# Order of a global attention and of the blocks of two pipelined layer stacks

**Profile.** The page is one execution under the profiler, slowest core; times in us unless marked ns, Lnnn a source line. Parts: engine busy times, 40 slices in busy tenths (PEclk is TensorE's granted clock), DMA queues, the critical chain, the costliest instruction groups (busy, mean ns, idle before and its releaser), DMA issues. The chain is left out here.

```text
span 906.6 us, 36834 instructions; the slowest of 8 cores (894.6 to 906.6 us)
## 1 busy us (share of the span) xinstructions
PE 800.1 (88%) x14802; PEld 573.4 (63%) x14802; DVE 679.4 (75%) x1238; ACT 652.1 (72%) x1342; POOL 667.6 (74%) x1031
## 2 busy tenths in 40 slices
PE   5699999999999989999878957998899889899885
PEld 2377777777777767667653234666666666666664
DVE  5788898899889989989642065887788788788752
ACT  4588788788788788788746725767787678777762
POOL 4988889888878989988411047888888788788740
PEclk9878888888888999999988958999999999999996
DMA  8744244425435436232107001234325343252110
GB/s 249 213 137 130 72 127 125 127 64 149 130 87 154 122 87 172 78 80 60 50 1 234 1 1 48 72 88 120 103 72 148 85 123 97 72 148 67 48 50 9
DMA packets 56058, 90.70 MB, mean 100 GB/s; under 512 B 10064, under 2 KB 17232, under 8 KB 55888
## 3 DMA queue, kind: packets, MB, share of 16 engines
q1 hardware_dynamic: 55888, 88.34, 35.4%
HBM read 34.63 MB, written 9.63 MB: 49 GB/s over the span
## 5 line engine op out<-in xcount | busy, mean ns | idle before, releaser
L1259 POOL TENSOR_TENSOR rot<-t 128x512 f32<-128x512 f32 x168 | 213.6, 1273 | 52.4 <-DVE t L1062 50.2
L1298 POOL TENSOR_TENSOR qkn<-rot,rn 128x512 f32<-128x512 f32 x168 | 173.2, 1042 | 3.8 <-POOL rn L1280 0.2
L840 ACT ACTIVATE sq<-duo 128x512 f32<-128x512 f32 x168 | 100.8, 601 | 61.5 <-PE duo L549 59.9
L1061 DVE TENSOR_TENSOR t<-duo,table 128x512 f32<-128x512 f32 x168 | 115.0, 685 | 33.5 <-ACT sq L840 24.9
L581 PE MATMUL duo<-ident,qkn 128*128 128x128 f32 x672 | 107.5, 291 | 12.2 <-POOL qkn L1298 9.7
L547 PE MATMUL duo<-w_pair,in_hi 128*128 128x512 f16 x252 | 104.0, 413 | 14.7 <-DVE t L1062 8.4
L1062 DVE TENSOR_TENSOR t<-duo,table 128x512 f32<-128x512 f32 x168 | 114.1, 679 | 0.0
L581 PEld LDWEIGHTS duo<-ident,qkn 128*128 128x128 f32 x672 | 81.0, 150 | 39.1 <-issue 19.3
L548 PE MATMUL duo<-w_pair,in_hi 128*128 128x512 f16 x252 | 103.8, 412 | 1.3 <-issue 1.3
L549 PE MATMUL duo<-w_pair,in_lo 128*128 128x512 f16 x252 | 103.7, 412 | 0.0
L1068 DVE TENSOR_REDUCE n<-sq 128x16 f32<-128x1024 f32 x84 | 101.8, 1212 | 1.7 <-ACT sq L840 1.0
(11 more groups left out here) (158 smaller groups left out, 1648.3 us busy)
## 6 DMA issues: line engine op xcount, KB each, us to landing
arena<-arena SPq DMA_DIRECT2D x252, 128.0 KB
arena<-arena SPq DMA_DIRECT2D x168, 64.0 KB
w_stage<-in_wqkv SPq DMA_DIRECT2D x36, 256.0 KB, 5.2
w_split<-w_pair SPq DMA_DIRECT2D x36, 256.0 KB, 3.8
w_pair<-w_split SPq DMA_DIRECT2D x36, 256.0 KB, 3.7
lw<-in_layer_w SPq DMA_DIRECT2D x24, 256.0 KB, 4.0
lw<-in_layer_w SPq DMA_DIRECT2D x24, 170.5 KB, 4.5
lw<-in_layer_w SPq DMA_DIRECT2D x12, 192.0 KB, 5.3
```

Source lines behind the costliest of these rows:

```text
L1061: dve.tensor_tensor(t1[:, b, :].rearrange("p (h d) -> p h d", d=DH), src, cos, ALU.mult)
L1259: pool.tensor_tensor(rot[:, c, :], t1[:, c % 2, :], t2[:, c % 2, :], ALU.add).then_inc(pool_add, 1)
L1298: pool.tensor_tensor(qkn[:, c, :].rearrange("p (h d) -> p h d", d=DH), rot[:, c, :].rearrange("p (h d) -> p h d", d=DH), rn[:, c, :].unsqu ...
```

**Starting point.**

| | before |
|---|---|
| median of 3 runs | 903.06 us |
| the profiled execution's own time | 908.36 us |
| its span on the slowest core (core 4) | 906.6 us |
| spans of the eight cores | 894.6 to 906.6 us |
| busy: TensorE / VectorE / ScalarE / GpSimd | 88% / 75% / 72% / 74% |
| first stack, global attention, second stack | to about 477 us, to about 521 us, to the end |

**Reference program.**

```python
x = x + 0.5 * ffn(layernorm(x))          # the stack of 6 layers
x = x + attn(layernorm(x))               # the global attention
x = x + 0.5 * ffn(layernorm(x))          # the same stack again
# ffn, for each of 6 layers:
#   x = local_attention(shift_tokens(x)) + x    16 heads of 64, windows of 32 tokens, l2-normed q and k, rotary
#   x = gelu_mlp(shift_tokens(x)) + x           layer norm, 128 -> 2 x 341 -> 128
def attn(x):                             # 16 heads of 8
    q, k, v = proj(Wq), proj(Wk), proj(Wv)
    w = sigmoid(einsum('bhqd,bhkd->bhqk', q, k) * SCALE)
    w = w / (w.sum(axis=-1, keepdims=True) + EPS)
    return einsum('bhqk,bhkd->bhqd', w, v) @ Wo.T
```

**Patch.** In the global attention the tensor engine starts the scores as soon as the first group's keys and queries are split; the projections of the other groups follow after units 1, 4 and 7. ScalarE loads the table of the sigmoid at the head of the stage and does only the first two roundings and the sigmoids; the other roundings, the copy of the values and the collecting move to VectorE. In both stacks blocks change places on four engines. No block of the stacks is added or dropped. The whole diff of the global attention:

```diff
@@ -1407,8 +1411,8 @@
         vaug = oT[:, :, :, :].rearrange("p a n t -> p (a n t)").rearrange("p (t h c) -> p t h c", t=TILES[0], h=GH)
         sig = w_stage[:, 0:8 * OWN].rearrange("p (a b t) -> p a b t", a=4, b=2)
         g_pe_q, g_act_hi, g_dve_st = sem("g_pe_q"), sem("g_act_hi"), sem("g_dve_st")
-        g_pe_v, g_act_v, g_pe_s, g_act_sig = sem("g_pe_v"), sem("g_act_v"), sem("g_pe_s"), sem("g_act_sig")
-        g_pe_o, g_act_o, g_zero = sem("g_pe_o"), sem("g_act_o"), sem("g_zero")
+        g_pe_v, g_dve_v, g_pe_s, g_act_sig = sem("g_pe_v"), sem("g_dve_v"), sem("g_pe_s"), sem("g_act_sig")
+        g_pe_o, g_dve_o, g_zero, g_dve_hi = sem("g_pe_o"), sem("g_dve_o"), sem("g_zero"), sem("g_dve_hi")
 
         def global_attention():
             hi16 = qkn[:, :, :].rearrange("p c d -> p (c d)").bitcast(F16).rearrange("p (a t) -> p a t", a=4)
@@ -1427,7 +1431,7 @@
 
 
 
-            LATER = {1: (4, 5), 5: (6, 7)}
+            LATER = {1: (2, 3), 4: (4, 5), 7: (6, 7)}
 
             COLLECTED = {PER_GROUP * (g + 1) + 6 - 2 * k: (g, k) for g in range(GROUPS - 1) for k in range(2)}
 
@@ -1457,7 +1461,7 @@
 
                         g, k = divmod(j, 2)
                         if j == 2:
-                            pe.wait_ge(g_act_v, 1)
+                            pe.wait_ge(g_dve_v, 1)
                         elif j >= 4:
                             pe.wait_ge(g_dve_st, j - 1)
                         if k == 0:
@@ -1487,10 +1491,10 @@
                     def apply(u):
 
                         g, t, _ = unit(u)
-                        pe.wait_ge(g_act_v, 1)
+                        pe.wait_ge(g_dve_v, 1)
                         pe.wait_ge(g_act_sig, u + 2)
                         if t == 0 and g >= 2:
-                            pe.wait_ge(g_act_o, g - 1)
+                            pe.wait_ge(g_dve_o, g - 1)
                         for i in range(HPG):
                             last = pe.matmul(ps[4 + g % 2][32 * i:32 * i + 32, 0:OWN], vaug[:, t, HPG * g + i, :],
                                              sig[:, (u + i // 2) % 4, i % 2, :], start=t == 0, stop=t == TILES[0] - 1,
@@ -1501,7 +1505,7 @@
                     def combine(g, k):
 
                         pe.wait_ge(g_dve_st, 8)
-                        pe.wait_ge(g_act_o, g + 1)
+                        pe.wait_ge(g_dve_o, g + 1)
                         pe.matmul(ps[6 + k][:, 0:OWN], sel[:, k, g, :], og[:, g, :], start=g == 0,
                                   stop=g == GROUPS - 1).then_inc(g_pe_nd, 1)
 
@@ -1510,8 +1514,6 @@
                     project(0)
                     project(1)
                     value()
-                    project(2)
-                    project(3)
                     for u in range(UNITS):
                         score(u)
                         for j in LATER.get(u, ()):
@@ -1529,22 +1531,12 @@
                     def high(j):
                         k = j % 2
                         act.wait_ge(g_pe_q, j + 1)
-                        if j >= 4:
-                            act.wait_ge(g_dve_st, j - 3)
                         act.activation(hi16[:, j % 4, 0:width[k]], bank(j)[:, 0:width[k]], ACT.Copy).then_inc(g_act_hi, 1)
 
-                    def collect(g):
-                        act.wait_ge(g_pe_o, PER_GROUP * (g + 1))
-                        act.activation(og[:, g, :], ps[4 + g % 2][:, 0:OWN], ACT.Copy).then_inc(g_act_o, 1)
+                    act.preload_act_table_set(TABLE_SIGMOID)
 
                     high(0)
                     high(1)
-                    act.wait_ge(g_ones, 1)
-                    act.wait_ge(g_pe_v, 1)
-                    act.activation(vaug[:, :, :, 0:GD], ps[6][:, :].rearrange("p (t h d) -> p t h d", t=TILES[0], h=GH),
-                                   ACT.Copy).then_inc(g_act_v, 1)
-                    high(2)
-                    high(3)
                     for u in range(UNITS):
                         g, t, h = unit(u)
                         act.wait_ge(g_pe_s, u + 1)
@@ -1552,18 +1544,16 @@
                             act.wait_ge(g_pe_o, u - 3)
                         act.activation(sig[:, u % 4, :, :], duo[h][:, :].rearrange("p (j t) -> p j t", j=2)[:, :, 0:OWN],
                                        ACT.Sigmoid, scale=GD ** -0.5).then_inc(g_act_sig, 1)
-                        for j in LATER.get(u, ()):
-                            high(j)
-                        if u > 2 and u % PER_GROUP == 2:
-                            collect(u // PER_GROUP - 1)
-                    collect(GROUPS - 1)
 
                 @block.vector
                 def _(dve):
                     def split(j):
 
                         g, k = divmod(j, 2)
-                        dve.wait_ge(g_act_hi, j + 1)
+                        if j < 2:
+                            dve.wait_ge(g_act_hi, j + 1)
+                        else:
+                            dve.wait_ge(g_dve_hi, j - 1)
                         if k == 1:
                             dve.scalar_tensor_tensor(q_st[:, g, :], hi16[:, j % 4, 0:OWN], slot[:, 0:1], bank(j)[:, 0:OWN],
                                                      ALU.mult, ALU.add).then_inc(g_dve_st, 1)
@@ -1571,14 +1561,31 @@
                             dve.scalar_tensor_tensor(k_st[:, g, :], hi16[:, j % 4, 0:SEQ], slot[:, 1:2], bank(j)[:, :],
                                                      ALU.mult, ALU.add).then_inc(g_dve_st, 1)
 
+                    def high(j):
+                        k = j % 2
+                        dve.wait_ge(g_pe_q, j + 1)
+                        if j >= 4:
+                            dve.wait_ge(g_dve_st, j - 3)
+                        dve.tensor_copy(hi16[:, j % 4, 0:width[k]], bank(j)[:, 0:width[k]]).then_inc(g_dve_hi, 1)
+
+                    def collect(g):
+                        dve.wait_ge(g_pe_o, PER_GROUP * (g + 1))
+                        dve.tensor_copy(og[:, g, :], ps[4 + g % 2][:, 0:OWN]).then_inc(g_dve_o, 1)
+
                     dve.wait_ge(g_loaded, 64)
-                    for j in range(4):
+                    split(0)
+                    split(1)
+                    dve.wait_ge(g_ones, 1)
+                    dve.wait_ge(g_pe_v, 1)
+                    dve.tensor_copy(vaug[:, :, :, 0:GD], ps[6][:, :].rearrange("p (t h d) -> p t h d", t=TILES[0], h=GH)).then_inc(g_dve_v, 1)
+                    for j in range(2, 8):
+                        high(j)
                         split(j)
                     dve.tensor_scalar(other_r, resid[:, SHIFT:SEQ], side[:, 1:2], None, ALU.mult).then_inc(g_own, 1)
                     dve.wait_ge(g_own, 1)
                     dve.scalar_tensor_tensor(resid2[:, :], resid[:, 0:OWN], side[:, 0:1], other_r, ALU.mult, ALU.add).then_inc(g_own, 1)
-                    for j in range(4, 8):
-                        split(j)
+                    for g in range(GROUPS):
+                        collect(g)
 
         stack(0)
         global_attention()
```

The order of VectorE and GpSimd in the stacks (before `else`: the first stack; behind it: the second):

```diff
@@ -1178,16 +1182,15 @@
                 for t in STEPS:
                     if n == TILES[0]:
                         if in_stack(t + 1):
-                            add_mask(t + 1, 0)
-                            row_max(t + 1, 0)
-                            add_mask(t + 1, 1)
                             row_max(t + 1, 1)
+                        if in_stack(t - 1):
+                            z_add(t - 1)
                         if in_stack(t + 3):
                             rotary(t + 3, 0)
                         if in_stack(t):
                             resid1(t)
-                        if in_stack(t - 1):
-                            z_add(t - 1)
+                        if in_stack(t - 3):
+                            z_scale(t - 3)
                         if in_stack(t + 2):
                             split_next(t + 2)
                         if in_stack(t + 1):
@@ -1201,9 +1204,6 @@
                             f_scale(t)
                         if in_stack(t + 1):
                             scale_out(t + 1, 0)
-                        if in_stack(t - 3):
-                            z_scale(t - 3)
-                        if in_stack(t + 1):
                             scale_out(t + 1, 1)
                         if in_stack(t + 3):
                             rotary(t + 3, 2)
@@ -1215,15 +1215,18 @@
                             rotary(t + 3, 3)
                         if in_stack(t):
                             resid2(t)
-                        if in_stack(t + 1):
-                            scale_weights(t + 1)
                         if in_stack(t + 3):
                             norm2(t + 3, 1)
+                        if in_stack(t + 2):
+                            add_mask(t + 2, 0)
+                            row_max(t + 2, 0)
+                            add_mask(t + 2, 1)
+                        if in_stack(t + 1):
+                            scale_weights(t + 1)
                     else:
                         if in_stack(t - 2):
```

(105 more changed lines are left out.)

16 lines of the change are left out of this document (2 added, 14 removed).

**Predicted.** It took a full TensorE to bound the first stack, a loop of waits the second, and TensorE the attention after the change. 903 minus 3, 3 and 2 gave about 895 us, between 883 and 906.

**Outcome.** New time over old: 0.9741, so faster.

| | before | after |
|---|---|---|
| median | 903.65 us (4 runs) | 879.49 us (877.9 to 881.71, 4 runs) |
| ratio, 95% interval | 1 | 0.9741 (0.9709 to 0.9774) |
| profiled execution, spans of the eight cores | 894.6 to 906.6 us | 868.5 to 877.1 us |
| first stack | 465.8 us | 458.6 us |
| global attention | 45.8 us | 42.2 us |

The three stages are worked out from the trace of each of the eight cores, and the median core is given: from the start to the first projection matmul of the attention, from there to the start of its last combining matmul, and from there to the end.

What follows compares the result with a forecast made beforehand.

Steps and rivals of the forecast that it cites:

- Second stack: Second stack: the next layer's table fills GpSimd's 0.64 us wait per tile for ScalarE's exponential; 8 us at best, 3 taken.
- The other side: Stacks: moved sums or a later first-stack stage lengthen each tile about 0.3 us, 12 us over 42 tiles, about 912; slower 0.17.
- First stack: First stack: TensorE is full, only the unthrottled part has some 7 us in 100 idle; 0 to 4 us gained, 2 taken.
- Attention: Global attention: sigmoids start some 4 us earlier, ScalarE gives up 4 to 8 us, TensorE becomes the limit; 3 us taken.
- The range: Whole kernel: between 883 and 906 us; chances 0.68 faster by over 0.3%, 0.15 within 0.3%, 0.17 slower.

**Why the prediction was right or wrong.**

The prediction was 895 us (883 to 906), made of 2 us for the first stack, 3 for the second and 3 for the attention. The kernel takes 879.5 us. The direction was right; the two stacks were mis-sized, and in the second the wrong wait was named.

**The main cause.** More than half of the gain, 14.7 us by the traces, lies in the second stack, whose tile is paced by a loop through GpSimd's order. In it GpSimd waited about 1 us in most tiles (0.96 in the one shown) between its first two adds, for VectorE's product of the second projection. TensorE now makes that projection ahead of the fourth turn of queries and keys, and ScalarE squares it ahead of the fourth store. With only these two moves undone, the stage went from 370.7 back to 382.2 us, the tile from 17.80 to 18.55, and the kernel from 879.5 to 891.2. It is needed, but not enough by itself: the two moves alone in the old kernel shortened the steady tile to 17.91 us and the stage by 3.7 us only, and the kernel took 901.8 us. There the last tile stayed at 18.5 us, and 20 of the 32 slow tiles had a stretch of the lower TensorE clock, against 7 before. With the sums moved ahead of the second residual and the late half of TensorE's step reordered as well, the stage lost 10.8 us and the kernel took 895.3.

**Second stack: 3 us, by GpSimd's wait of 0.64 us for ScalarE's exponential, which the next layer's table would fill.** This is the step that failed. The prediction was right that the tile is a loop of waits that an order can shorten, and it chose the wrong wait. With the table put back where it stood, the tile stayed at 17.78 us and the stage at 369.9: the table fills a wait ahead of the first add there, about as long as the one it leaves (that kernel's 885.7 us is not told apart from 879.5). The wait that mattered was as visible in the page before, over both stacks, as 52.4 us of idle time ahead of GpSimd's adds, 50.2 of them for VectorE's product:

```profile
L1259 POOL TENSOR_TENSOR rot<-t 128x512 f32<-128x512 f32 x168 | 213.6, 1273 | 52.4 <-DVE t L1062 50.2
```

In the second stack alone the two waits were close, 16.0 us for the product and 15.1 for the exponential between 570 and 830 us on core 0, so the size of the wait did not tell them apart; undoing each move did.

**The other side: the sums, moved ahead of the second residual, lengthen each tile by 0.3 us.** The opposite holds. With the sums put back, the tile stayed at 17.79 us and the last tile went from 14.4 to 18.2; the move wins about 3 us of the stage, in one tile. VectorE has room for them there: ahead of the scaling of the outputs it waits 14.1 us for TensorE in 14 waits, between 570 and 830 us on core 0 of the kernel after. The first stack's tiles did not get longer either.

**First stack: TensorE is full, at most 4 us.** The term was mis-sized (2 taken, 7.2 measured). Its rows came from one core, on which TensorE was busy 98.9 of 100 us at a granted clock of 0.82 and 92.4 at 1.00, and the step from there to at most 4 us went by busy shares alone; the slow tiles were not in it. The windows of core 0 in the same execution, at a granted clock of 1.00 and in the stretch in which core 4 had 0.82:

```profile
200.00:300.00 100.00, 92.56 (x2051) 70.81 (x2050) 93.45 (x167) 82.79 (x179) 92.22 (x141) 1.00 0.46 129
```

TensorE has idle time, and VectorE and GpSimd are as busy. On the cores without that lower clock (all but 4 and 5 before, all eight after) most tiles of the first stack changed little, 16.8 to 16.7 us on average; the five at every fourth place fell from 18.7 to 17.7, which is 5 of the 7.2 us. They are the tiles in which TensorE pauses by itself, as the last section shows, and the pauses in them grew shorter, from 1.6 to 1.0 us on average. The stage takes 458.5 to 459.2 us in four kernels with its new order (467.2 in a fifth, where four cores had a lower granted clock in it) and 465.1 to 467.5 in the five with the old one, so the gain is made in it. Which of its moves does it stays open: the new order of the first stack was not run alone or in parts.

**Attention: TensorE becomes the limit, 3 us of the 4 to 8 that ScalarE gives up.** This held: 45.8 to 42.2 us, and with the new attention alone the kernel before took 901.1 us, 42.2 of them in this stage (the time alone, 0.9944 to 1.0007 of the one before, does not tell it from no change). ScalarE's wait for scores rose from 3.2 to 7.6 us while TensorE's busy time in 48 us stayed at 39.7.

**The range** failed with the two stacks' terms: 5 us of the first stack and 12 of the second were not in it.

**What to carry to other kernels.**

In a software pipeline with several full engines, look for the loop that paces one step in the chain of waits over a single step, and ask of each wait in it whether the move fills that very wait; here, filling another wait of the same engine only moved it. A move that shortens the loop may pay little until what stands next to it has room, so try it alone and undone: here the same pair of moves was worth 3.7 us of its stage alone and 11.5 in the new order. Read busy shares from a core whose granted clock is that of the others, and look at the drain of the last tile by itself, where work that was hidden stands on the path.

**What the hardware showed that was not expected.**

TensorE pauses inside runs of equal small matmuls that wait for nothing. In the weight loads of the kernel after (core 0; idle before the group in brackets) a group of 96 score loads is cut behind 83:

```profile
676.13 0.98 PEld L594 LDWEIGHTS sv_all<-kT,qT 64*32 64x32 f32 x83 [0.17 <-issue]
679.11 0.17 PEld L594 LDWEIGHTS sv_all<-kT,qT 64*32 64x32 f32 x13 [2.00 <-issue]
```

Counting TensorE's records from its first (30,298 in all), every pause of over 1 us between the starts of two records of one line in the window scores and outputs (lines 594 and 622), on all eight cores, stands at a record whose number leaves 187 when divided by 256: 54 of 54 in the kernel before, 56 of 56 after, 61 of 61 with the second projection moved alone, and 549 of 549 in the ten kernels together. Between the longer ones lie 2,816 records, 11 times 256, the work of four tiles; this is why every fourth tile is slow, in all kernels alike. The page's instruction queue moved 118 packets of together 1.93 MB, and 30,298 / 256 is 118.4. So the pauses, 1.0 to 3.4 us each in the three kernels named, come at the borders of blocks of 256 instructions, when such a border falls in a run of short matmuls. The packets fit them one by one: in each of the 549 pauses TensorE went on 1.1 to 1.7 us after the latest packet of that queue had landed, and at none of the other borders (each core's first left out) did it go on less than 1.1 us after the packet that belongs to it (half of them 3.5 us or more). Behind some of the pauses the granted clock falls to 0.50 for a while, and such a tile of the second stack takes about 21 us instead of some 19.4. The Trainium skill says in "Runtime: NRT & Kernel Launch", Instruction fetch mechanics, that an engine's instructions are refilled in blocks of 256 and that crossing a border is mostly hidden. The spacing agrees with the trace; in these two lines alone the hiding fails at 4 to 10 of the 118 borders of a core in those three kernels. Shifting the count so that borders fall elsewhere was not tried.
